# 8, 3, 3 and 4 dummy matmuls ahead of the bank waits of graph 0's input tiles and first projection

## The chip, the cores and the metric

The kernel runs on the 8 cores of one Trainium2 chip. There are 16 independent graphs; each core computes two of them and talks to no other core. The time is that of the slowest core, in microseconds on the device. Cores 0 to 3 lie on one die, cores 4 to 7 on the other. All cores run the same program on different graphs.

## The reference

For each graph of 512 nodes with 384 features, and an adjacency matrix of 512 x 512, the reference is:

```python
h = jnp.maximum(_layernorm(x), 0.0)
x = x + attention(h, adj)        # 12 heads of 32: softmax(q k^T / sqrt(32) + beta*adj, masked where adj == 0) v
h = jnp.maximum(_layernorm(x), 0.0)
x = x + digcn(h, adj)            # 2 layers: u = h h^T / sqrt(384), a = softmax(u), a*adj renormalised,
return x                         #   upper part times h Wl, diagonal times h Ws, lower part times h Wr, layernorm, relu
```

## The kernel before

Each core handles graph 0 and graph 1 of its own. A graph is cut into 4 tiles of 128 nodes (k or t = 0 to 3). The engines run in parallel, each through its own list of steps. The list is written by hand: the table SLOTS gives each step (a kind, a graph b, a number k) a slot, and every engine takes its steps in the order of the slots, shifted by a few lags. TensorE therefore works through its steps strictly in that order, and a step that waits holds up everything behind it.

The start of graph 0 goes like this. Loads of x, of weights and of adjacency rows are issued from SyncE and ScalarE. Each tile of x is normalised on VectorE (steps `la` and `lb`: statistics on L762 and L764, then xn on L778; the inverse root in between is two small instructions on GpSimd, L940 and L943). TensorE turns the normalised tile (step `h1`, L455: three transposes into one PSUM bank). ScalarE makes the high half (L653) and VectorE the low half (L812) of `h1_t`, as two f16 parts; the latter increments `emptied["h1"]`, which also says that the bank is free. Beside this, the weights are scaled and split: the first 128 columns of Wq and Wk by ScalarE (L691) and VectorE (L919), all of Wv by GpSimd (step `wv`: L948, L950, L952).

Then TensorE runs `qk` 0 and 1 (L449), the first projections of queries and keys: `qk` 0 in four spans of 128 nodes with 9 matmuls each, since it can start once three tiles are there, and `qk` 1 with 9 matmuls of 512 columns. After them come `v` 0 and 1 (L449, 9 matmuls of 384 columns each), and then scores, transposes of probabilities, products with v and the later stages, with work of several kinds between each other to the end.

The pieces `h1` and early `qk`, `v` share two PSUM banks, 6 and 7, in turn. `take_bank` (L432) makes a piece wait until the piece that had the bank before it has been read: `h1` 0 and 1 wait for nothing, `h1` 2 waits for `emptied["h1"]` of tile 0, `h1` 3 for that of tile 1, `qk` 0 for that of tile 2, `qk` 1 for that of tile 3. The data wait of `h1` k is on `ln_out` of tile k.

`warm` (L573) issues dummy matmuls of 128 x 128 by 512 columns in f16 from the constant `tri` into bank 0, whose content is later overwritten; nothing reads it, and nobody waits for the semaphore `warmed`. Twelve of them stand at the start of TensorE's program (WARM_FIRST), and one stands in `h1` 1, 2 and 3 each, behind the bank wait and ahead of the data wait (WARM_BETWEEN).

VectorE's order in this stretch is: statistics of tiles 2 and 3, xn of tiles 1 and 2, low half of h1 tile 0, Wq's low half (L919), low half of tile 1, xn of tile 3, Wk's low half (L919), low halves of tiles 2 and 3.

Of the kernel before, what the change touches and what calls it, by code (L numbers as in the profile page):

```python
# [57 lines left out]
def w_mix(layer, mat):  # L58
    return 3 + MATS * layer + mat
# [20 lines left out]
SCORE_BANKS, TURN_BANKS, SIDE_BANKS = (0, 1), (2, 3), (6, 7)  # L80
# [2 lines left out]
AHEAD = 2  # L83
EXP_AHEAD = 0

WARM_FIRST, WARM_BETWEEN = 12, 1

# [154 lines left out]
def build(nc, x, adj, weights, rows, cols, beta, heads, out):  # L244
    ctx = ExitStack()
    with ctx:
        def sb(name, shape, dt=F32):
            return ctx.enter_context(nc.sbuf_tensor(name, shape, dt))

        def sem(name):  # L250
            return ctx.enter_context(nc.semaphore(name))
# [28 lines left out]
        tri = sb("tri", [P, 2, 2, P], F16)  # L280
# [16 lines left out]
        ps = ctx.enter_context(nc.psum_tensor("ps", [P, 8, N], F32))  # L297
# [19 lines left out]
        warmed = sem("warmed")  # L317
# [47 lines left out]
        def nodes(t):  # L365
            return slice(P * t, P * t + P)
# [44 lines left out]
        def wait_taken(eng, i, n):  # L411

            for vector in range(2):
                if takes(i, n, vector):
                    eng.wait_ge(pt_ready[vector], takes(i, n, vector))
# [15 lines left out]
        def _(pe):  # L431
            def take_bank(kind, b, k):  # L432

                bank, before = BANKS[kind, b, k]
                if before == "wide":
                    pe.wait_ge(masked, UNITS)
                elif before == "scores":
                    pe.wait_ge(masked, B * UNITS)
                elif before == "turned":
                    wait_taken(pe, B - 1, UNITS - 1)  # L440
                elif before:
                    pe.wait_ge(emptied[before[0]], PER[before[0]] * before[1] + before[2] + 1)
                return ps[:, bank, :]

            def split_product(dst, left, right, chunks):
                last = None
                terms = [(c, a, b) for c in chunks for a, b in SPLITS]
                for n, (c, a, b) in enumerate(terms):
                    last = nc.tensor.matmul(dst, left(c, a), right(c, b), start=(n == 0),  # L449
                                            stop=(n == len(terms) - 1))  # L450
                return last

            def turn(dst, src, tiles):
                for j in tiles:
                    last = nc.tensor.transpose(dst[:, nodes(j)], src(j), ident[:, :])  # L455
                return last

            def piece(kind, b, k):
                dst = take_bank(kind, b, k)
                if kind in ("h1", "xt"):  # L460

                    norm = LN1 if kind == "h1" else LN2 if k < T else CTX
                    if (kind, b) == ("h1", 0) and k:
                        warm(WARM_BETWEEN)
                    pe.wait_ge(ln_out[norm], T * b + k % T + 1)
                    last = turn(dst, lambda c: xn[:, k % T, nodes(c)], range(C))
                elif kind == "qk":
# [6 lines left out]
                    for span in [nodes(t) for t in range(T)] if (b, k) == (0, 0) else [slice(0, N)]:  # L474
                        pe.wait_ge(emptied["h1"], T * b + span.stop // P)
                        last = split_product(dst[:, span], lambda c, a: w16[:, WQ + k % 2, c, a, nodes(k // 2)],
                                             lambda c, a: h1_t[:, a, c, span], range(C))
                elif kind == "v":
                    pe.wait_ge(emptied["h1"], T * b + k + 1)
                    if b == 0 and k == 0:  # L480
                        pe.wait_ge(w_lo[WV], 1)
                    last = split_product(dst[:, 0:D], lambda c, a: h1_t[:, a, c, nodes(k)],
                                         lambda c, a: w16[:, WV, c, a, :], range(C))
                elif kind == "pv":
# [5 lines left out]
                    for c in range(T):  # L490
                        for g in range(G):
                            last = nc.tensor.matmul(dst[HD * g:HD * g + HD, 0:P],  # L492
                                                    v_nat[:, c, P * m + HD * g:P * m + HD * g + HD],
                                                    pt[:, (UNITS * b + G * k + g) % PT_RING, nodes(c)], start=(c == 0),
                                                    stop=(c == T - 1), tile_position=(0, HD * g))
                elif kind == "ot":
                    pe.wait_ge(emptied["pv"], STEPS * b + k + 1)
                    last = nc.tensor.transpose(dst[:, 0:P], o_t[:, k % 2, :], ident[:, :])  # L498
                elif kind == "u":
# [3 lines left out]
                    for c in range(C):  # L503
                        for a, bb in SPLITS:
                            last = nc.tensor.matmul(dst[:, P * t:N], ht[:, a, c, nodes(t)], ht[:, bb, c, P * t:N],  # L505
                                                    start=(c == 0 and a == bb), stop=(c == C - 1 and a == 1))
                    if t > 0:
                        pe.wait_ge(emptied["u"], PER["u"] * b + k)
                        last = turn(dst, lambda j: u_sb[:, j, nodes(t)], range(t))
                elif kind == "pr":  # L510
                    layer, t, mat = k // (MATS * T), k % (MATS * T) // MATS, k % MATS
                    pe.wait_ge(emptied["xt"], PER["xt"] * b + T * layer + t + 1)
                    if b == 0:
                        pe.wait_ge(mix_lo, MATS * layer + MATS)
                    last = split_product(dst[:, 0:D], lambda c, a: ht[:, a, c, nodes(t)],
                                         lambda c, a: w16[:, w_mix(layer, mat), c, a, :], range(C))
                elif kind == "wt":
                    wait_both(pe, u_norm, ACT_DIVIDES, PER["wt"], b, k)
                    last = turn(dst, lambda j: u_sb[:, k % T, nodes(j)], range(T))
                else:  # L520
# [8 lines left out]
                    for side, c in terms:  # L529
                        for a, bb in SPLITS:  # L530
                            lhs = wd[:, side, a, t, :] if c == t else wt[:, a, c, nodes(t)]
                            last = nc.tensor.matmul(dst[:, 0:D], lhs, h16[:, side, bb, c, :], start=(n == 0),  # L532
                                                    stop=(n == 3 * len(terms) - 1))
# [39 lines left out]
            def warm(count):  # L573

                for _ in range(count):
                    last = nc.tensor.matmul(ps[:, SCORE_BANKS[0], :], tri[:, 0, 0, :],
                                            tri[:, :, :, :].rearrange("p s a q -> p (s a q)"), start=True, stop=True)
                last.then_inc(warmed, 1)

            pe.wait_ge(tri_made, 2)  # L580
            warm(WARM_FIRST)
            pe.wait_ge(made, 4)
            for n in SLOT_RANGE:
                if 0 <= n + AHEAD < UNITS and (n + AHEAD) % G == 0:
                    group_scores(n + AHEAD)
                elif UNITS <= n + AHEAD < B * UNITS:
                    scores(n + AHEAD - UNITS)
                for s in ORDER["pe"].get((n, False), ()):
                    piece(*s)
                if 0 <= n - 1 < B * UNITS:  # L590
                    turn_probs(*divmod(n - 1, UNITS))
                for s in ORDER["pe"].get((n, True), ()):
                    piece(*s)
# [536 lines left out]
```

## Time and profile before

| | us |
|---|---|
| median of 3 runs | 306.69 |
| lowest and highest | 305.04, 306.9 |
| the profiled execution: its time | 307.64 |
| the profiled execution: span of its slowest core | 305.8 |
| spans of its eight cores | 301.8 to 305.8 |
| TensorE busy on that core | 286.7 (94%) |
| VectorE, ScalarE, GpSimd busy | 247.0, 180.8, 143.6 |

The span goes from a core's first to its last instruction; the time of the execution also has what lies around it, here 1.84 us. The trace holds all eight cores. The granted clock of TensorE is given as a share of 2.4 GHz: 1.00 is 2.4 GHz, 0.50 is 1.2 GHz. In the table of engines PE is TensorE's matmuls, PEld its weight loads, DVE VectorE, ACT ScalarE, POOL GpSimd.

### The profile page before, as it was taken

The numbers are of one execution on the slowest core, as the hardware profiler recorded it, in microseconds if no ns is written. First come the engines' busy times: TensorE is split into PE (matmuls) and PEld (weight loads), VectorE is DVE, ScalarE is ACT, GpSimd is POOL, SyncE is SP. The second block draws the span as 40 slices with busy tenths as digits, with TensorE's granted clock in tenths as the row PEclk, the third lists the DMA queues.
The fourth block names the chain that finished last, engine by engine and source line by source line (L and its number), as shares of the span: only waits on it lengthen the run. The fifth ranks groups of instructions, "written<-read, shape, count | busy, mean of one in ns | idle before, by whom it ended". The sixth has DMA issues, their size and how long they took to land.

```text
span 305.8 us, 7236 instructions; the slowest of 8 cores (301.8 to 305.8 us)
## 1 busy us (share of the span) xinstructions
PE 286.7 (94%) x2566; PEld 190.8 (62%) x2566; DVE 247.0 (81%) x686; ACT 180.8 (59%) x433; POOL 143.6 (47%) x190
## 2 busy tenths in 40 slices
PE   6499999999999999999999999999989989999990
PEld 2274666656577775767777676776755656666650
DVE  2837899978888885798989798869787699958796
ACT  1433999999989783479647784865624361215510
POOL 4599670271593658125223214616286122631563
PEclk9669999999999999999999999999999999999996
DMA  6990002037536990040000000040010000000002
GB/s 148 295 294 19 1 6 76 2 113 197 161 105 188 278 210 6 3 133 4 5 0 2 0 3 1 2 115 24 32 48 29 0 0 2 0 3 1 2 0 103
DMA packets 13795, 20.00 MB, mean 65 GB/s; under 512 B 1344, under 2 KB 10816, under 8 KB 13632
## 3 DMA queue, kind: packets, MB, share of 16 engines
q1 hardware_dynamic: 12352, 18.09, 20.3%
q10 hardware_dynamic: 1408, 1.45, 1.8%
q8 instruction: 21, 0.34, 0.5%
q14 instruction: 14, 0.11, 0.1%
HBM read 16.39 MB, written 3.15 MB: 64 GB/s over the span
## 4 chain that ended last, share of the span: by engine, by line
PE 82%; DVE 11%; DMA 2%; issue 2%; POOL 1%; ACT 1%; SPq 0%; DVEq 0%; ACTq 0%
PE ps L449 31%; PE ps L455 20%; PE ps L532 10%; PE ps L492 7%; PE ps L505 6%; PE ps L560 3%; PE ps L547 3%; DMA x_res<-in_x 2%; DVE ln_st L762 1%; PE ps L498 1%; DVE u_sb L851 1%; DVE xn L908 1%; DVE xn L778 1%; DVE xn L781 1%; DVE sp L721 1%
## 5 line engine op out<-in xcount | busy, mean ns | idle before, releaser
L449 PE MATMUL ps<-w,ht 128*128 128x384 f16 x432 | 75.9, 326 | 0.0
L601 ACT ACTIVATE sp<-sp,neg_max 128x512 f32<-128x512 f32 x96 | 69.0, 720 | 6.2 <-DVE neg_max L721 6.1
L721 DVE CUSTOM_DVE_ANT_0 sp<-ps,maskb 128x512 f32<-128x512 f32 x96 | 64.5, 685 | 8.2 <-PE ps L547 4.9
L613 ACT ACTIVATE pt<-ps 128x512 f32<-128x512 f32 x81 | 47.9, 592 | 17.9 <-PE ps L455 16.5
L449 PEld LDWEIGHTS ps<-w,ht 128*128 128x128 f16 x432 | 42.1, 98 | 25.8 <-DVE ht L812 0.3
L455 PE MATMUL ps<-ident,sp 128*128 128x128 f32 x384 | 57.1, 276 | 0.7 <-issue 0.5
L455 PEld LDWEIGHTS ps<-ident,sp 128*128 128x128 f32 x384 | 44.6, 141 | 13.0 <-issue 6.6
L989 POOL TENSOR_TENSOR h<-hf,h 128x384 f16<-128x384 f32 x32 | 30.1, 949 | 46.2 <-ACT h L676 46.1
L1002 POOL TENSOR_TENSOR x_res<-x_res,o_n 128x128 f32<-128x128 f32 x24 | 11.8, 496 | 51.2 <-DVE o_n L841 51.0
L449 PE MATMUL ps<-h_t,w 128*128 128x512 f16 (+1 forms) x135 | 27.4, 365 | 1.0 <-DVE h_t L812 1.0
L532 PE MATMUL ps<-h,wt 128*128 128x384 f16 x144 | 26.7, 326 | 0.0
L492 PE MATMUL ps<-pt,v_nat 128*32 128x128 f32 x768 | 25.1, 275 | 0.0
L634 ACT ACTIVATE u_sb<-u_sb,u_neg 128x512 f32<-128x512 f32 x16 | 11.4, 712 | 20.0 <-PE ps L455 20.0
L676 ACT ACTIVATE h<-hf 128x384 f16<-128x384 f32 x32 | 16.1, 517 | 11.6 <-DVE hf L890 11.6
L492 PEld LDWEIGHTS ps<-pt,v_nat 128*32 128x32 f32 x768 | 19.7, 109 | 4.8 <-issue 4.2
L943 POOL TENSOR_TENSOR ln_rs<-ln_ve,minus_half 128x1 f32<-128x1 f32 x32 | 20.8, 651 | 2.7
L505 PE MATMUL ps<-ht 128*128 128x512 f16 (+3 forms) x144 | 21.6, 299 | 0.0
L940 POOL TENSOR_SCALAR ln_ve<-ln_mv 128x1 f32<-128x1 f32 x32 | 8.3, 259 | 27.5 <-DVE ln_mv L764 26.6
L890 DVE SCALAR_TENSOR_TENSOR hf<-ps,row_t 128x384 f32<-128x384 f32 x32 | 17.4, 552 | 4.7 <-PE ps L449 3.9
L449 PEld LDWEIGHTS ps<-h_t,w 128*128 128x128 f16 x135 | 13.6, 113 | 11.0 <-DVE h_t L812 1.4
L851 DVE TENSOR_SCALAR_CACHE_REDUCE u_sb<-ps 128x512 f32<-128x512 f32 x16 | 11.1, 691 | 11.4 <-PE ps L505 6.0
L969 POOL TENSOR_SCALAR hs<-maskb 128x512 f32<-128x512 f32 x7 | 14.5, 2066 | 11.2 <-issue 9.7
(94 smaller groups left out, 491.9 us busy)
## 6 DMA issues: line engine op xcount, KB each, us to landing
u_sb<-in_weights SPq DMA_DIRECT2D x4, 576.0 KB, 9.1
adj_mix<-in_adj SPq DMA_DIRECT2D x2, 1024.0 KB, 7.3
row_t<-in_rows SPq DMA_DIRECT2D x1, 1920.0 KB, 17.4
adj_mix<-in_weights SPq DMA_DIRECT2D x3, 576.0 KB, 5.1
q_pack<-heads SPq DMA_DIRECT2D x12, 128.0 KB, 5.2
k_pack<-heads SPq DMA_DIRECT2D x12, 128.0 KB, 3.6
out<-x_res SPq DMA_DIRECT2D x8, 192.0 KB, 1.9
maskb<-in_adj SPq DMA_DIRECT2D x4, 256.0 KB, 10.1
```

Of the source, the lines that this page charges most:

```text
L449: last = nc.tensor.matmul(dst, left(c, a), right(c, b), start=(n == 0), stop=(n == len(terms) - 1))
L455: last = nc.tensor.transpose(dst[:, nodes(j)], src(j), ident[:, :])
L492: last = nc.tensor.matmul(dst[HD * g:HD * g + HD, 0:P], v_nat[:, c, P * m + HD * g:P * m + HD * g + HD], pt[:, (UNITS * b + G * k + g) % P ...
L505: last = nc.tensor.matmul(dst[:, P * t:N], ht[:, a, c, nodes(t)], ht[:, bb, c, P * t:N], start=(c == 0 and a == bb), stop=(c == C - 1 and ...
L532: last = nc.tensor.matmul(dst[:, 0:D], lhs, h16[:, side, bb, c, :], start=(n == 0), stop=(n == 3 * len(terms) - 1))
L601: nc.scalar.activation(sp[:, r, :], sp[:, r, :], ACT.Exp, bias=neg_max[:, n:n + 1], scale=-1.0, accum_out=z_att[:, n:n + 1]).then_inc(expe ...
L613: nc.scalar.activation(pt[:, (UNITS * i + n) % PT_RING, :], ps[:, TURN_BANKS[n % 2], :], ACT.Copy).then_inc(pt_ready[0], 1)
L676: nc.scalar.activation(h16[:, mat, 0, t, :], hf[:, mat, :], ACT.Copy).then_inc(pr_hi, 1)
L721: nc.vector.tensor_tensor_reduce(sp[:, r, :], ps[:, bank, :], maskb[:, t, :], -SCORE_SCALE, BIG, ALU.add, ALU.min, neg_max[:, n:n + 1]).th ...
L890: nc.vector.scalar_tensor_tensor(out=hf[:, mat, :] if mat < 2 else hs[:, t, :], in0=src[:, 0:D], scalar=1.0 / W_SCALE, in1=row_t[:, b_mix( ...
L943: nc.gpsimd.tensor_tensor(ln_rs[:, norm, t:t + 1], ve, minus_half[:, :], ALU.pow).then_inc(ln_inv[norm], 1)
L989: nc.gpsimd.tensor_tensor(h16[:, mat, 1, t, :], hf[:, mat, :], h16[:, mat, 0, t, :], ALU.subtract).then_inc(pr_lo, 1)
```

## The change

The single dummies behind the bank waits of `h1` 1, 2 and 3 go. In their place stand 0, 8, 3 and 3 dummies ahead of the bank waits of `h1` 0 to 3 of graph 0, and 4 ahead of that of graph 0's `qk` 0. Together 18 dummies stand where there were 3. Each dummy now increments `warmed`, where before the last of each call did.

```diff
-WARM_FIRST, WARM_BETWEEN = 12, 1
+WARM_FIRST, WARM_TURNS, WARM_FOLD = 12, (0, 8, 3, 3), 4
 
             def piece(kind, b, k):
+                if (kind, b) == ("h1", 0):
+                    warm(WARM_TURNS[k])
+                elif (kind, b, k) == ("qk", 0, 0):
+                    warm(WARM_FOLD)
                 dst = take_bank(kind, b, k)
                 if kind in ("h1", "xt"):
 
                     norm = LN1 if kind == "h1" else LN2 if k < T else CTX
-                    if (kind, b) == ("h1", 0) and k:
-                        warm(WARM_BETWEEN)
                     pe.wait_ge(ln_out[norm], T * b + k % T + 1)
 
             def warm(count):
 
                 for _ in range(count):
-                    last = nc.tensor.matmul(ps[:, SCORE_BANKS[0], :], tri[:, 0, 0, :],
-                                            tri[:, :, :, :].rearrange("p s a q -> p (s a q)"), start=True, stop=True)
-                last.then_inc(warmed, 1)
+                    nc.tensor.matmul(ps[:, SCORE_BANKS[0], :], tri[:, 0, 0, :],
+                                     tri[:, :, :, :].rearrange("p s a q -> p (s a q)"),
+                                     start=True, stop=True).then_inc(warmed, 1)
```

## Rows read from the trace of the kernel before

**Rows 1.** The cores: span and mean granted TensorE clock of three of them.

```profile
core 0: 305.1 us, clock 0.984
core 1: 305.8 us, clock 0.974
...
core 3: 301.8 us, clock 0.992
```

**Rows 2.** The page: chain that ended last on core 1, shares of the span.

```profile
PE 82%; DVE 11%; DMA 2%; issue 2%; POOL 1%; ACT 1%; SPq 0%; DVEq 0%; ACTq 0%
```

**Rows 3.** Stretches of core 6: limits, length, busy time of each engine, clock, DMA.

```profile
10.39:15.33 4.94, 3.48 (x11) 1.76 (x12) 4.89 (x8) 2.07 (x6) 3.90 (x5) 0.50 0.97 305
15.33:21.61 6.28, 6.28 (x46) 4.86 (x47) 1.84 (x3) 1.42 (x2) 5.83 (x5) 0.61 0.99 329
21.61:305.80 284.19, 271.98 (x2495) 182.23 (x2493) 236.50 (x667) 175.05 (x422) 129.40 (x166) 0.99 0.17 51
```

**Rows 4.** Timeline of TensorE, core 6: start, length, instruction, idle before and releaser.

```profile
7.55 0.38 PE L576 MATMUL ps<-tri 128*128 128x512 f16 x1
10.39 0.90 PE L455 MATMUL ps<-ident,xn 128*128 128x128 f32 x3 [2.46 <-DVE xn L778]
...
13.45 0.90 PE L455 MATMUL ps<-ident,xn 128*128 128x128 f32 x3 [0.37 <-DVE xn L778]
15.33 6.44 PE L449 MATMUL ps<-h_t,w 128*128 128x128 f16 x45 [0.98 <-DVE h_t L812]
```

**Rows 5.** Stretches of core 3, same columns as rows 3.

```profile
12.98:17.28 4.30, 4.13 (x46) 2.84 (x47) 1.85 (x3) 1.63 (x4) 4.06 (x4) 1.00 0.95 276
17.28:301.80 284.52, 271.96 (x2494) 182.18 (x2494) 237.40 (x667) 175.18 (x422) 133.44 (x169) 0.99 0.18 57
```

**Rows 6.** Timeline of TensorE, core 3: both projections, then the v product.

```profile
12.98 4.13 PE L449 MATMUL ps<-h_t,w 128*128 128x128 f16 x45 [0.39 <-DVE h_t L812]
17.28 3.09 PE L449 MATMUL ps<-w,h_t 128*128 128x384 f16 x18 [0.17 <-POOL w L952]
```

**Rows 7.** Timeline of VectorE, core 6: low halves of Wq, xn tile 3, Wk.

```profile
11.27 0.55 DVE L919 SCALAR_TENSOR_TENSOR w<-pt,w 128x384 f16<-128x384 f32 x1
...
12.32 1.07 DVE L778 TENSOR_SCALAR xn<-x_res,ln_mv,ln_rs 128x384 f32<-128x384 f32 x1
13.31 1.49 DVE L919 SCALAR_TENSOR_TENSOR w<-pt,w 128x384 f16<-128x384 f32 x1
```

**Rows 8.** Timeline of GpSimd, core 6: the first two steps of Wv.

```profile
12.03 1.15 POOL L948 TENSOR_SCALAR u_sb<-u_sb 128x1152 f32<-128x1152 f32 x1 [0.74 <-DMA u_sb<-in_weights]
13.25 1.14 POOL L950 CAST w<-u_sb 128x1152 f16<-128x1152 f32 x1
```

**Rows 9.** Timeline of core 1, VectorE and GpSimd: low half of tile 1, xn 3, Wv.

```profile
11.76 0.56 DVE L812 SCALAR_TENSOR_TENSOR h_t<-ps,h_t 128x384 f16<-128x384 f32 x1
12.22 1.15 POOL L948 TENSOR_SCALAR u_sb<-u_sb 128x1152 f32<-128x1152 f32 x1 [1.03 <-DMA u_sb<-in_weights]
12.23 1.36 DVE L778 TENSOR_SCALAR xn<-x_res,ln_mv,ln_rs 128x384 f32<-128x384 f32 x1
```

**Rows 10.** Timeline of weight loads, core 1: one of the twelve first dummies.

```profile
3.62 0.15 PEld L576 LDWEIGHTS ps<-tri 128*128 128x128 f16 x1 [0.28 <-issue]
```

**Rows 11.** Chain of waits in order of time, core 1: nine matmuls of 512 columns.

```profile
33.12 1.94 PE ps L449 x9
```

**Rows 12.** Timeline of TensorE, core 0: tile 0, its dummy, tile 1, the projections.

```profile
7.89 0.83 PE L455 MATMUL ps<-ident,xn 128*128 128x128 f32 x3
8.53 0.41 PE L576 MATMUL ps<-tri 128*128 128x512 f16 x1
9.89 0.55 PE L455 MATMUL ps<-ident,xn 128*128 128x128 f32 x3 [0.95 <-DVE xn L778]
...
14.48 6.18 PE L449 MATMUL ps<-h_t,w 128*128 128x128 f16 x45 [0.98 <-DVE h_t L812]
```

**Rows 13.** Stretches of core 0, same columns as rows 3.

```profile
9.89:14.48 4.59, 2.66 (x12) 1.32 (x12) 4.58 (x8) 2.07 (x6) 3.92 (x5) 0.73 1.01 319
```

## The prediction

> **What bounds the kernel now.** I read the cores first: core 1 ends at 305.8 with a mean granted clock of 0.974, core 3 at 301.8 with 0.992 [rows 1]. The chain that ended last is 82% TensorE [rows 2], so a core that starts its TensorE work later ends later. The stretches show where the cores part. On core 6, also at 305.8, TensorE has the v product's first matmul at 21.61, and 284.19 us remain to the end [rows 3]; on core 3 it comes at 17.28, and 284.52 us remain [rows 5]. The remainder is the same within 0.33 us, so the start, up to the v product, makes up the 4 us between them, and what a core gains there it keeps.
>
> Two things make core 6's start long. First, the clock: it is 0.50, that is 1.2 GHz, from 10.39 to 15.33 and for most of the projections (mean 0.61) [rows 3]. It fell while TensorE waited 2.46 us for xn of tile 1, after one dummy at 7.55 [rows 4]. The 45 matmuls of `qk` 0 and 1 take 6.28 us to the v product's first [rows 3]; on core 3, at 1.00, they take 4.13 [rows 5, 6]. Second, VectorE: xn of tile 3 takes 1.07 and Wk's low half 1.49, where Wq's took 0.55 [rows 7]. Both lie over GpSimd's steps on Wv and end 0.2 to 0.4 us after the step that they lie over (13.39 after 13.18, 14.80 after 14.39) [rows 7, 8]. `qk` 0 then waits for VectorE, whose low half of tile 2 frees its bank: TensorE idles 0.98 us, up to 15.33 [rows 4]. The change is about the first thing and cannot touch the second directly.
>
> **The price of a dummy.** At 1.2 GHz: one weight load of 0.15 and a pause of 0.28, so 0.43 each [rows 10]. At 2.4 GHz nine matmuls of the same 512 columns take 1.94, so 0.216 each [rows 11].
>
> **Part by part, on core 6.** *The eight ahead of `h1` 1.* They begin where the one did, at 7.55, and end at 7.55 + 8 x 0.216 = 9.28. xn of tile 1 lets `h1` 1 start at 10.39, so 1.11 us of the wait are left as cover; they cost nothing. At 1.2 GHz they would end at 10.99, 0.60 late. I take the first: the single dummy there took 0.38 with its tail [rows 4], less than 0.43.
>
> *`h1` 1 to 3 and the threes.* With the clock kept, three transposes take 0.55, as on core 0 [rows 12], and not 0.90 [rows 4]. `h1` 1 ends at 10.94, three dummies (0.65) at 11.59, `h1` 2 at 12.14, three more at 12.79. `h1` 3 can't start before xn of tile 3, which ends at 13.39 [rows 7]; 0.60 us are left as cover. At 0.43 they would be two times 1.29, with the transposes at 0.90: 10.39 + 0.90 + 1.29 + 0.90 + 1.29 = 14.77, 1.4 late.
>
> Does the earlier end of `h1` 1 and 2 help? Tile 1's low half stands on VectorE behind Wq's, which ends at 11.82 whatever TensorE does [rows 7]; xn of tile 3 can come some 0.1 us earlier and still finds GpSimd's step, begun at 12.03 [rows 8]. I count nothing. The bound on the gain is what GpSimd's steps cost VectorE, under the rivals.
>
> *The four ahead of `qk` 0.* `h1` 3 runs from 13.45 to 14.00, the four to 14.86. The bank comes free at 15.33: 0.47 us of cover. At 1.2 GHz: 13.45 + 0.90 + 1.72 = 16.07, 0.74 late. On core 3 `qk` 0 had waited only 0.39 [rows 6], so four dummies of 0.86 make it up to 0.47 late; 0.17 of that lies in the wait for Wv before the v product [rows 6]. The rest, 0.3 us, falls on a core that ends 4 us before the slowest.
>
> *The projections.* `qk` 0 still starts at 15.33, but at 2.4 GHz: 4.13 in place of 6.28, so 2.15 us less [rows 3, 5]. The first v matmul comes at 19.46.
>
> *The rest.* The increments of `warmed` have no waiter. No load, no queue and no other engine's step is moved. The dummies write bank 0, which TensorE itself fills later, in its own order.
>
> **The sum.** Core 6 ends at 19.46 + 284.19 = 303.65 or, with core 3's remainder, at 303.98 [rows 3, 5]: 1.8 to 2.15 less than 305.8. I take 1.9, nearer core 3's, since a core with an early start had the longer remainder. Core 1, with the same span and clock, I take to go like it. Core 0 saves 6.18 - 4.13 = 2.05 in the projections; its eight dummies begin at 8.53 and end at 10.26, where `h1` 1 could go at 9.89 [rows 12], so at most 0.37 is given back: 305.1 to at most 303.4. So core 6 or 1 stays the slowest, at 303.9. The profiled execution, 307.64, would be 305.7. The median of the runs lies 0.95 below that execution and has the same start to go through; from it, 306.69 - 1.9 = 304.8.
>
> **Rule against row.** Core 0's clock was 1.00 at 9.89 and its mean to 14.48 is 0.73 [rows 13], so it fell 2.1 us later, at 12.0 (2.1 at 1.00 and 2.5 at 0.50), though no wait ahead of that was over 0.95 us. The Trainium skill (TensorE: Matmul & The Clock Gate, section HAM oscillation) puts the fall down to one long wait between bursts; by it the waits left on core 6, none over 1.11, could not cost the clock, and the sum would be the 1.9. The trace doesn't agree on core 0, and by its rows waits of this size can still cost the clock: that is the second rival.
>
> **The rivals.** *GpSimd's hold on VectorE goes too: 303.1.* On core 1 xn of tile 3 started at 12.23, and GpSimd's step at 12.22 [rows 9]; a start 0.1 earlier would have xn first. All cores would then begin like core 3 and end near 302.1 (301.8 and the 0.3 above): 3.7 less, 303.0 to 303.1. For it: core 3, and the 0.01 us on core 1. Against it: core 6, where GpSimd was 0.29 ahead [rows 7, 8], and the slowest core counts. The Trainium skill (SBUF — State Buffer, section SBUF: two separate sides) says that VectorE and GpSimd share a pair of ports, which the first to start holds for its whole instruction. That agrees with the ends in rows 7 and 8 and would make core 1 alone jump by this.
>
> *The clock falls all the same: 306.6.* On core 6 waits of 1.11, 0.60 and 0.47 are left, where there were 2.46, 0.37 and 0.98, and core 0 lost its clock over a wait of 0.95 and shorter ones. For it: that. Against: between them now stand 14 dummies and three tiles, where core 0 had two single dummies and two tiles. If it falls before `h1` 3, the projections keep their 6.28 and the four dummies come 0.74 late: 0 to 0.7 us more than before. If it falls only within the projections, part of the 2.15 is saved: up to 1 less. So 305.7 to 307.4; middle 306.6.
>
> *Slower: the eight run at 1.2 GHz.* This needs a core whose clock is still 1.2 GHz when tile 0's transposes end. Core 0 is near it: those took 0.83 at 7.89, against 0.55 for tile 1's, and the dummy behind them 0.41 [rows 12]. Were its clock to rise later, the eight would end at 8.53 + 3.44 = 11.97 and, all at 1.2 GHz, `h1` 1 at 12.80, three at 14.09, `h1` 2 at 14.92, three at 16.21, `h1` 3 at 17.04, four at 18.76: `qk` 0 is 4.3 late. If the projections then run at 2.4 GHz, core 0 ends at 305.1 + 4.3 - 2.05 = 307.35, 1.55 above 305.8, so 308.2; if not, at 309.4, so 310.3. It decides from the point where core 0's `qk` 0 is 2.75 late: the 2.05 that the projections give back and the 0.7 that core 0 ends ahead of core 6. Against it: the clock had risen on core 6 by 7.55 and on core 0 at about 8.53, and with the eight TensorE works on without a pause.
>
> **Chances.** Clock kept, VectorE's delay stays: 0.62, and its own range is 304.0 to 305.6. GpSimd's hold goes too: 0.08. The clock falls all the same: 0.21. Slower: 0.09. The predicted time is the likeliest's, 304.8. The range, 303.2 to 306.9, takes in the likeliest, and of the clock that falls all but its late end; it leaves out most of the first rival and the slower one, under 0.2 together. A measurement of this kernel tells about 1% from no change, here 3.07 us. Faster by more (below 303.6): the first rival and a little of the likeliest, 0.12. Slower by more (above 309.8): half of the last rival, 0.05. Within: 0.83.
>
> **What would show it.** Right: on every core the clock at 1.00 from tile 0 to the end of the projections, 45 matmuls in 4.1 us, the first v matmul at or before 19.7 on the slowest core, 284.2 to 284.6 us behind it, and eight dummies that end before `h1` 1's data. Wrong: a stretch at 0.50 between 10 and 20 us on the slowest core; `h1` 1 released by its dummies, not by VectorE; a first v matmul that waits for Wv or a bank; a remainder over 285.

## The result, and the profile after

The changed kernel is a little faster: 305.44 us median of 21 runs (304.72 to 306.11), beside 307.27 of the kernel before on the same chip. The ratio is 0.9958, 95% interval 0.9941 to 0.9976, which is 1.3 us (0.7 to 1.8) of 307.27. The ratios are not quotients of the medians, here and below; the two medians lie 1.8 us apart. Executions in which a whole die ran at a lower clock are left out of every ratio here. The forecast was 304.8, 1.9 us less, in a range of 303.2 to 306.9.

The profiled execution took 305.45, its spans are 301.3 to 303.7. The spans and mean clocks of three cores after, beside [rows 1]:

```profile
core 0: 301.3 us, clock 0.991
core 1: 303.7 us, clock 0.993
core 2: 302.5 us, clock 0.990
```

No core is below 0.990; before, two of eight stood at 0.974. Core 1 is the slowest now. Its stretches have the same columns as [rows 3]: the wait for tile 1, then up to the first projection, both projections, and the rest:

```profile
7.15:10.24 3.09, 1.89 (x11) 0.69 (x8) 1.73 (x5) 0.49 (x1) 0.89 (x2) 1.00 0.97 271
10.24:15.12 4.88, 3.59 (x19) 1.81 (x20) 4.30 (x8) 2.37 (x7) 2.76 (x4) 1.00 1.01 296
15.12:19.09 3.97, 3.97 (x46) 2.91 (x47) 1.37 (x3) 1.42 (x2) 3.80 (x3) 1.00 0.99 320
19.09:303.70 284.61, 272.10 (x2495) 182.15 (x2493) 236.57 (x667) 175.08 (x422) 132.07 (x169) 0.99 0.18 54
```

The clock column is 1.00 where [rows 3] had 0.50 and 0.61. The projections take 3.97 to v's first matmul, where they took 6.28; the rest takes 284.61, against 284.19. The column reads 1.00 also ahead of 7 us, where the first twelve dummies come 0.43 us apart [rows 10]; there the lengths of the instructions tell more than the column. TensorE's timeline on core 1 answers to [rows 4]:

```profile
7.15 1.89 PE L578 MATMUL ps<-tri 128*128 128x512 f16 x8
10.24 0.55 PE L455 MATMUL ps<-ident,xn 128*128 128x128 f32 x3 [1.20 <-DVE xn L780]
...
13.32 0.52 PE L455 MATMUL ps<-ident,xn 128*128 128x128 f32 x3 [0.87 <-DVE xn L780]
13.68 1.03 PE L578 MATMUL ps<-tri 128*128 128x512 f16 x4
15.12 4.13 PE L449 MATMUL ps<-h_t,w 128*128 128x128 f16 x45 [0.42 <-DVE h_t L814]
```

On this core the eight, the second threes and the four end inside a wait (tile 2 comes right behind the first threes, as forecast): 1.20 us are left before tile 1, 0.87 before tile 3, 0.42 before the first projection. All three waits are for VectorE. Ahead of tile 3 VectorE had itself waited 0.56 us for ScalarE, ahead of Wq's low half. In the last wait is GpSimd's hold, as in [rows 7, 8]; on core 1 it now falls on Wk's low half alone:

```profile
11.76 0.56 DVE L921 SCALAR_TENSOR_TENSOR w<-pt,w 128x384 f16<-128x384 f32 x1 [0.56 <-ACT w L693]
12.70 0.47 DVE L780 TENSOR_SCALAR xn<-x_res,ln_mv,ln_rs 128x384 f32<-128x384 f32 x1
13.09 1.51 DVE L921 SCALAR_TENSOR_TENSOR w<-pt,w 128x384 f16<-128x384 f32 x1
...
13.04 1.15 POOL L950 TENSOR_SCALAR u_sb<-u_sb 128x1152 f32<-128x1152 f32 x1 [1.90 <-DMA u_sb<-in_weights]
14.27 1.33 POOL L952 CAST w<-u_sb 128x1152 f16<-128x1152 f32 x1
```

On six of the eight cores the four do not end inside a wait. On core 6 VectorE's low half of tile 2 is done at 13.28, and the projections start behind the dummies at 13.71, some 0.4 us later:

```profile
12.73 0.55 DVE L814 SCALAR_TENSOR_TENSOR h_t<-ps,h_t 128x384 f16<-128x384 f32 x1
12.84 1.03 PE L578 MATMUL ps<-tri 128*128 128x512 f16 x4
...
13.71 4.12 PE L449 MATMUL ps<-h_t,w 128*128 128x128 f16 x45
```

These six cores end 1.0 to 2.4 us before the slowest.

### The profile page after: what moved, and what is told of

The parts are those of the page before. It is cut to its first block, busy times and chain, and to the rows that moved or that the text cites. A ratio compares the mean times of both kernels' runs of the same rounds, so it can differ in the third digit from the quotient of the medians.

```text
span 303.7 us, 7268 instructions; the slowest of 8 cores (301.3 to 303.7 us)
## 1 busy us (share of the span) xinstructions
PE 285.9 (94%) x2581; PEld 189.4 (62%) x2581; DVE 245.8 (81%) x686; ACT 180.6 (59%) x433; POOL 143.1 (47%) x190
## 4 chain that ended last, share of the span: by engine, by line
PE 79%; DVE 10%; DMA 3%; POOL 3%; issue 2%; ACT 1%; SPq 0%; DVEq 0%; ACTq 0%
PE ps L449 29%; PE ps L455 20%; PE ps L534 11%; PE ps L494 7%; PE ps L507 6%; PE ps L562 3%; PE ps L549 3%; DMA pt<-in_weights 3%; POOL ln_rs L945 1%; PE ps L500 1%; DVE u_sb L853 1%; DVE xn L910 1%; DVE hf L892 1%; DVE ln_st L764 1%; DVE xn L783 1%
## 5 line engine op out<-in xcount | busy, mean ns | idle before, releaser
L449 PE MATMUL ps<-h_t,w 128*128 128x512 f16 (+1 forms) x135 | 25.2, 337 | 0.4 <-DVE h_t L814 0.4
L534 PEld LDWEIGHTS ps<-h,wt 128*128 128x128 f16 x144 | 14.0, 98 | 8.6
L603 ACT ACTIVATION_READ_ACCUMULATOR sp<-sp,neg_max 128x1 f32 x96 | 19.0, 197 | 0.0
```

The source lines that it names most:

```text
L603: nc.scalar.activation(sp[:, r, :], sp[:, r, :], ACT.Exp, bias=neg_max[:, n:n + 1], scale=-1.0, accum_out=z_att[:, n:n + 1]).then_inc(expe ...
```

## Experiments

The theory: the dummies pay by keeping TensorE at 2.4 GHz up to the projections, and cost nothing while they end inside a wait. The rivals: the gain comes from the dummies having left the path of the transposes; the count or the place is of no matter; or what sets the slowest core is GpSimd's hold or late loads. For each run, the lines quoted under its code cut say what was expected of it before it was measured.

Beside the ratios, every execution gives a mean clock for each core. In the profiles of the kernel before, of the changed kernel and of the kernel without dummies, the cores that kept 1.00 through the first 20 us of the column have means of 0.990 and more, those that lost it 0.988 or less. So "clock lost" below counts the core executions with a mean of 0.989 or less, over all executions that the ratios use. A short loss can escape this count: in the second profile of 1, 3, 3; 4 core 7 stood at 0.50 from 11 to 14 us and has a mean of 0.990.

| dummies (h1 1, 2, 3; qk 0) | clock lost | ratio to before |
|---|---|---|
| before: 1, 1, 1; 0, behind the bank waits | 407 of 712 | 1 |
| none | 72 of 80 | 1.0003 |
| 1, 1, 1; 4 | 43 of 96 | 0.9983 |
| 8, 1, 1; 0 | 21 of 80 | 0.9955 |
| 1, 3, 3; 4 | 2 of 72, 11 of 80 | 0.9974, 0.9946 |
| 8, 3, 3; 4 (the change) | 0 of 320 | 0.9958, 0.9954, 0.9936 |
| the same, behind the bank waits | 3 of 80 | 1.0001 |
| 16, 3, 3; 4 | 4 of 96 | 1.0042 |

**No dummies.**

```diff
+WARM_FIRST, WARM_TURNS, WARM_FOLD = 12, (0, 0, 0, 0), 0
```

> No dummy after the first twelve. Clock theory (the dummies pay only by keeping TensorE at 2.4 GHz): the granted clock falls to 0.50 near 10 us on every core and the 45 matmuls of the two projections take 5.3 to 6.5 us, v's first matmul on the slowest core at 21.5 to 22; ratio to before 0.999 to 1.004. Rival (the old single dummies only stood in the way of the transposes, and their going is the gain): tiles 1 to 3 come 0.2 to 0.4 us earlier and the ratio is 0.996 to 0.999.

Measured: 307.37 us against 306.59, ratio 1.0003 (0.9973 to 1.0033). Seven of the eight profiled cores lost the clock; 45 matmuls took 5.2 to 6.7 us on those, 4.13 on the eighth. The slowest, core 3, by stretches (wait for tile 1, tiles, projections):

```profile
7.49:10.51 3.02, 0.49 (x5) 0.25 (x3) 1.74 (x5) 1.01 (x2) 0.89 (x2) 0.99 0.97 277
10.51:15.54 5.03, 2.67 (x9) 1.50 (x10) 4.98 (x8) 2.07 (x6) 3.90 (x5) 0.50 0.94 292
15.54:21.98 6.44, 6.44 (x46) 4.91 (x47) 2.00 (x3) 1.42 (x2) 5.99 (x5) 0.60 0.99 324
```

It is core 6 of [rows 3] again, with v's first matmul at 21.98. The rival that the old dummies stood in the way finds no support: without any, nothing is gained. This run alone does not settle it, since the clock was also lost more often (72 of 80, against 116 of 240 before on that chip), which could hide a small gain. The next run bounds it.

**Only the four.**

```diff
+WARM_FIRST, WARM_TURNS, WARM_FOLD = 12, (0, 1, 1, 1), 4
```

> 1, 1, 1 and 4 dummies ahead of the bank waits. If the last gap, ahead of the first projection, is the one that decides: mean clock under 0.99 in under a tenth of the core executions, ratio 0.994 to 0.998. If the work between tiles 1 and 3 decides: under 0.99 in a quarter to a half of them, ratio 0.997 to 1.001.

Measured: 307.21 against 307.81, ratio 0.9983 (0.9961 to 1.0005); the clock is lost in nearly half of the core executions, both as the second branch expected. The single dummies stand here ahead of the bank waits, where the kernel before has them behind; this and the four together bring 0.17%, 0.39% at the interval's far end, and no gain is shown. TensorE on the slowest core, 2, shows why the four alone bring little:

```profile
10.09 0.55 PE L455 MATMUL ps<-ident,xn 128*128 128x128 f32 x3 [2.33 <-DVE xn L780]
...
13.26 0.88 PE L455 MATMUL ps<-ident,xn 128*128 128x128 f32 x3 [1.40 <-DVE xn L780]
13.93 1.91 PE L578 MATMUL ps<-tri 128*128 128x512 f16 x4
15.64 4.49 PE L449 MATMUL ps<-h_t,w 128*128 128x128 f16 x45
```

The clock was lost ahead of tile 3. The four then take 1.91 and not 1.03, and end without a wait behind them, so they themselves set the start of the projections, some 0.6 us after VectorE's low half of tile 2. That is the case of the prediction's "0.74 late". The clock is back early in the projections: 4.49 for the 45 matmuls.

**Only the eight.**

```diff
+WARM_FIRST, WARM_TURNS, WARM_FOLD = 12, (0, 8, 1, 1), 0
```

> 8, 1, 1 and 0 dummies, placed as in the changed kernel. If the eight alone hold the clock: 45 matmuls in 4.1 us on all cores, ratio 0.994 to 0.998 as for the whole change. If the later waits need their own: the fall moves from 10 us to 12 to 15.5 us on cores where GpSimd holds VectorE, 45 matmuls there take 5 to 6.3 us, v's first matmul on the slowest core after 20.5, ratio 0.998 to 1.001.

Measured: 305.81 against 306.59, ratio 0.9955 (0.9925 to 0.9986), so the ratio went the first way; the second happens on single cores. (The medians alone would give 0.9975, and by medians the next set, without the eight, is the faster of the two on this chip, so these two are not ranked.) In the profile six cores kept the clock, core 0 lost it at 12 to 13 us, and core 2, the slowest at 305.2, at about 15.5, behind these two waits:

```profile
13.18 0.52 PE L455 MATMUL ps<-ident,xn 128*128 128x128 f32 x3 [1.62 <-DVE xn L780]
14.97 5.76 PE L449 MATMUL ps<-h_t,w 128*128 128x128 f16 x45 [1.27 <-DVE h_t L814]
```

The eight take the loss from 116 of 240 to 21 of 80; what stays comes on cores that wait for VectorE again later, where the threes and the four stand.

**The threes and the four without the eight, twice.**

```diff
+WARM_FIRST, WARM_TURNS, WARM_FOLD = 12, (0, 1, 3, 3), 4
```

> 1, 3, 3 and 4 dummies, placed as in the changed kernel. If the wait for tile 1 is what costs the slowest cores their clock: a fall near 10 us on the cores that wait over 2 us for tile 1, where threes and fours then run at 0.43 us each, 45 matmuls in 4.5 to 6.3 us, ratio 0.998 to 1.002. If the threes and the four suffice: ratio 0.994 to 0.998.

> 1, 3, 3 and 4 dummies once more, beside the changed kernel. If the eight are needed on the cores that wait long for tile 1: a fifth or more of the core executions have a mean clock under 0.99, the median is 0.5 to 1.5 us above that of the changed kernel. If the threes and the four hold the clock by themselves, as on all cores of its first profile: under a twentieth of the core executions below 0.99, the median within 0.3 us of the changed kernel's.

Measured: 305.46 against 306.59, ratio 0.9974 (0.9944 to 1.0004), and on another chip 305.85 against 307.81, 0.9946 (0.9920 to 0.9973), beside the changed kernel's 305.55 and 0.9936 (0.9912 to 0.9960) there. The second time neither branch came out as written: 11 of 80 lost the clock, and the median lies 0.30 us above the changed kernel's. The first profile has every core at 1.00, the second three of eight at 0.50 for a while. Core 1 of the first, then core 4 of the second, TensorE:

```profile
10.70 0.55 PE L455 MATMUL ps<-ident,xn 128*128 128x128 f32 x3 [2.90 <-DVE xn L780]
```

```profile
10.39 0.90 PE L455 MATMUL ps<-ident,xn 128*128 128x128 f32 x3 [2.23 <-DVE xn L780]
11.09 1.49 PE L578 MATMUL ps<-tri 128*128 128x512 f16 x3
...
14.39 1.03 PE L578 MATMUL ps<-tri 128*128 128x512 f16 x4
15.38 4.13 PE L449 MATMUL ps<-h_t,w 128*128 128x128 f16 x45
```

On core 4 the clock is gone at tile 1, the threes run at 1.2 GHz without a pause, and it is back ahead of tile 3: the projections take 4.13. What remains of the loss is the threes' own length. On top of the others a gain in time by the eight is not shown (305.55 and 305.85 on one chip, intervals overlapping); with them no core execution is counted as lost.

**The same dummies behind the bank waits.**

```diff
+                dst = take_bank(kind, b, k)
                 if (kind, b) == ("h1", 0):
                     warm(WARM_TURNS[k])
                 elif (kind, b, k) == ("qk", 0, 0):
                     warm(WARM_FOLD)
-                dst = take_bank(kind, b, k)
```

> The same 8, 3, 3 and 4 dummies, but each set behind the bank wait of its piece. Clock theory with the cover counted in the prediction: the clock stays at 1.00, but the four come after the bank is free and lie on the path: the projections start 0.85 us later on the slowest core, 45 matmuls still in 4.1 us; gain smaller by 0.85 of 306 us, ratio 0.997 to 1.000. Rival (where the dummies stand is of no matter): ratio as for the change, 0.994 to 0.998.

Measured: 306.14 against 306.59, ratio 1.0001 (0.9963 to 1.0039). The gain is not to be seen, and the clock is kept in all but 3 of 80 core executions. Core 6, TensorE:

```profile
14.62 1.04 PE L578 MATMUL ps<-tri 128*128 128x512 f16 x4 [1.12 <-DVE h_t L814]
15.50 4.12 PE L449 MATMUL ps<-h_t,w 128*128 128x128 f16 x45
```

The bank came free at 14.6; the four then push the projections to 15.50, 0.88 later. The profile bears out that the four lie on the path there. The ratio is less sharp: in three of the ten executions one core lost its clock and was the slowest (308.58 to 308.93), the other seven took 305.15 to 306.70, and the interval overlaps that of the change. So how much of the missing gain is the place, and how much those three executions, is not shown.

**Sixteen for the eight, beside the change.**

```diff
+WARM_FIRST, WARM_TURNS, WARM_FOLD = 12, (0, 16, 3, 3), 4
```

> The changed kernel again, to stand beside the next runs on one chip. Both theories: ratio to before 0.994 to 0.998, the clock at 1.00 through the projections on all cores.

> 16 dummies for the eight. By the prices of the prediction they end at 10.4 to 12 us, 8 x 0.216 = 1.73 us later than the eight. Theory: `h1` 1 is then released by its dummies and not by VectorE on every core, 0.3 to 1.5 us late; the first projection comes 0.2 to 1.0 us later on cores without GpSimd's hold, and hardly later where the hold sets it; ratio to before 0.996 to 1.000. Rival (the dummies are free at any count): ratio as for the changed kernel.

Measured: the change 305.77 against 307.44, ratio 0.9954 (0.9927 to 0.9980); with sixteen 308.19, ratio 1.0042 (1.0014 to 1.0070). That is 2.4 us over the changed kernel, well past what was expected. Core 0, VectorE and GpSimd, then TensorE:

```profile
13.45 1.40 DVE L780 TENSOR_SCALAR xn<-x_res,ln_mv,ln_rs 128x384 f32<-128x384 f32 x1
14.77 2.73 DVE L921 SCALAR_TENSOR_TENSOR w<-pt,w 128x384 f16<-128x384 f32 x1
...
13.49 1.14 POOL L952 CAST w<-u_sb 128x1152 f16<-128x1152 f32 x1
14.72 2.37 POOL L954 TENSOR_TENSOR w<-u_sb,w 128x1152 f16<-128x1152 f32 x1
```

```profile
8.47 3.62 PE L578 MATMUL ps<-tri 128*128 128x512 f16 x16
11.92 0.49 PE L455 MATMUL ps<-ident,xn 128*128 128x128 f32 x3
...
18.03 4.13 PE L449 MATMUL ps<-h_t,w 128*128 128x128 f16 x45 [1.65 <-DVE h_t L814]
```

The dummies end at 11.92 with no wait left, as priced. The expectation left out what is late next: VectorE's low half of tile 1, and with it xn of tile 3, come after GpSimd has begun Wv; xn of tile 3 then lies over one of GpSimd's steps and Wk's low half over the next, the longest. Six of eight cores were held, in the changed kernel's three profiles two, two and none. On the slowest core the first projection starts at 18.03, against 15.55 in the changed kernel's profile on this chip: a delay of 1.7 us became 2.5.

**GpSimd waits for VectorE.**

```diff
                 pool.wait_ge(wv_loaded, 16)
+                pool.wait_ge(w_lo[WK], 1)
```

> The changed kernel with one more wait: GpSimd begins its work on Wv only after VectorE has made Wk's low half. Theory (what is left on the slowest core is GpSimd's hold on VectorE): xn of tile 3 takes 0.47 and Wk's low half 0.55 on every core, the projections start at 12.3 to 14 us on all, and v's first matmul waits for Wv, which ends up to 1 us later: first v matmul at 17 to 18.3 on all cores, slowest span 302.3 to 303, ratio to before 0.991 to 0.995, 0.002 to 0.004 under the changed kernel. Rival (late x loads set the slowest core, and the hold is hidden): spans and ratio as for the changed kernel.

Measured: 305.63, ratio 0.9945 (0.9920 to 0.9971), beside the changed kernel's 305.77 and 0.9954. xn of tile 3 and Wk's low half take 0.47 and 0.55 to 0.56 on all eight cores, so the hold is gone. Yet the spans are not better: the slowest is 304.2, not under 303. On that core (5) ScalarE got Wq late, and VectorE stood behind it:

```profile
11.69 0.52 ACT L693 ACTIVATE w<-pt 128x384 f16<-128x384 f32 x1 [3.94 <-DMA pt<-in_weights]
```

The ratio lies in the expected range, but only 0.0009 under the changed kernel's, where 0.002 to 0.004 was expected; that and the spans are nearer to the rival. With the hold gone Wv ends later (on core 5 v's first matmul comes 4.23 us after the first projection, not 3.95), and in this profile a late load of Wq sets the slowest core.

**Wv made by ScalarE and VectorE, with the change and without.**

```diff
-put("wv", 0, -83.9)
+put("wx", 0, -24.2)
...
+                elif kind == "wx":
+                    act.wait_ge(wv_loaded, 16)
+                    nc.scalar.activation(w16[:, WV, :, 0, :], staged(WV), ACT.Copy,
+                                         scale=W_SCALE).then_inc(w_hi[WV], 1)
...
+                elif kind == "wx":
+                    dve.wait_ge(w_hi[WV], 1)
+                    nc.vector.scalar_tensor_tensor(out=w16[:, WV, :, 1, :], in0=staged(WV), scalar=W_SCALE,
+                                                   in1=w16[:, WV, :, 0, :], op0=ALU.mult,
+                                                   op1=ALU.subtract).then_inc(w_lo[WV], 1)
...
-                elif kind == "wv":
-                    split_weight(WV)
```

> The changed kernel with Wv's two halves made by ScalarE and VectorE, after tile 3's halves, and not by GpSimd. If GpSimd's hold on VectorE is what is left: xn of tile 3 and Wk's low half take 0.47 and 0.55 on every core, Wv is ready by 17.5 us, first v matmul at 16.5 to 18, slowest span 301.5 to 302.8, ratio 0.989 to 0.994. Rival: GpSimd's masks, now earlier, hold VectorE in the same place, and the ratio is that of the changed kernel, 0.994 to 0.998.

> The changed kernel on the chip of the next three runs. Ratio to before 0.994 to 0.998; no core execution with a mean clock under 0.99.

> The kernel before (single dummies) with Wv's halves made by ScalarE and VectorE. If the clock and GpSimd's hold are two separate costs of the slowest core: the hold's 0.9 us goes here as well, and the clock is still lost on many cores: ratio 0.995 to 0.999, mean clock under 0.99 in a fifth to a half of the core executions. If the hold is what makes the waits in which the clock falls: the clock is kept nearly everywhere and the ratio is 0.991 to 0.995, as with both.

Measured with the change: 304.86, ratio 0.9926 (0.9902 to 0.9950), 0.9 us under the changed kernel's 305.77 on the same chip; spans 301.5 to 303.1, and the clock lost in 0 of 88 core executions. Without the change: 305.94 against 307.81, ratio 0.9945 (0.9925 to 0.9965), the clock lost in 54 of 96. On the slowest core of the first, 4, VectorE has its short times and still some time to spare for Wv:

```profile
12.56 0.47 DVE L784 TENSOR_SCALAR xn<-x_res,ln_mv,ln_rs 128x384 f32<-128x384 f32 x1
12.95 0.55 DVE L930 SCALAR_TENSOR_TENSOR w<-pt,w 128x384 f16<-128x384 f32 x1
...
15.30 1.36 DVE L804 SCALAR_TENSOR_TENSOR w<-u_sb,w 128x1152 f16<-128x1152 f32 x1 [0.49 <-ACT w L627]
```

So taking Wv off GpSimd is a gain of its own: it leaves the clock about as often lost as before (54 of 96, against 140 of 224 on that chip) and still brings 0.55%, more than expected. Whether the two gains add up in full is not shown (0.46% and 0.55% alone, 0.74% together, each to about a quarter of a percent, on two chips). Nor is it shown that all of it is the hold: the edit also changes when Wv is ready and when GpSimd starts its masks, and in the run before, the hold was gone and the time hardly moved. This version, with both, has the lowest median here.

## Why the prediction was right, and where its size was off

**The place and the mechanism.** The clock is at 1.00 to the end of the projections on every profiled core. 45 matmuls take 4.13, as said. (The sum set these 4.13, the length of the group, against 6.28, the time to v's first matmul; like with like it is 3.97 against 6.28, so 2.31 less and not 2.15.) v's first matmul on the slowest core is at 19.09, forecast 19.46; the rest 284.61, forecast 284.19 to 284.52; the span 303.7, forecast 303.9. The kernel without dummies, and the eight and the four alone, show that the gain follows the clock: where it was lost in the profile without dummies, 45 matmuls took 1.1 to 2.5 us more. Over three chips, the cores of the kernel before with a lost clock had mean spans of 303.5 to 303.9, the others 302.3 to 302.4. Those 1.2 to 1.5 us are not all the clock's, since a core that waits longer starts later as well. The gain is above all one of the slowest core: on the two chips where the cores of both kernels are on record, the span of the slowest core fell by 1.4 and 1.9 us in the mean, the span over all cores by 0.3 and 0.5.

**The cover.** 1.11, 0.60 and 0.47 us were forecast as left over, 1.20, 0.87 and 0.42 were measured, on the slowest core. The dummies cost nothing there, and behind the wait (0.88 late) or at sixteen (no wait left) they do. On cores with a shorter wait they cost something in the changed kernel too, as forecast for core 3 (up to 0.47 late): the 0.4 us of the six cores above. In the changed kernel's third profile all eight cores, the slowest (302.9) among them, start the projections right behind the four.

**The step that was mis-sized.** Most of the 0.64 us between the forecast 304.8 and the measured 305.44 lies in the base: 306.69 was the median of three executions, and the 21 on that chip, these three among them, have 307.27. The gain itself, 1.9, was measured as 1.3 (0.7 to 1.8) by the ratio, and as 1.4 and 2.0 on two other chips, so it was rather high. The step behind it is the last line of the sum, which took the profiled execution's 1.9 off the median since it "has the same start to go through". It does not always in size: that execution had two cores at a mean clock of 0.974, and a mean of 0.980 or less comes in 28 of 89 executions of the kernel before on three chips, though its slowest core had lost the clock in 86 of the 89. In it GpSimd also held VectorE on five of eight cores; in the profiles of the kernel without dummies and of those with fewer it was one or two. How much each of these took off the 1.9 is open.

**The rivals.** *The clock falls all the same* did not happen in any of 320 core executions. It was rightly feared of a smaller set: with the eight alone it fell on core 2 behind waits of 1.62 and 1.27, and on core 0 in one of 0.65 that came after one of 1.33. *Slower, by the eight at 1.2 GHz* did not happen either; core 3 and core 7 of the profile were near it, with tile 0's transposes at 0.85 and 0.78, and `h1` 1 came right behind its dummies there. By these lengths the sign "1.00 from tile 0" does not hold on those two. Sixteen showed how it would have gone. *GpSimd's hold goes too* came half true: two of eight cores were held, one of them the slowest. Whether that is the order of the loads or the change is open, with one profile of the kernel before. Moving Wv off GpSimd was worth 0.9 us, only making it wait 0.1.

**The two rules.** By the Trainium skill (TensorE: Matmul & The Clock Gate, section HAM oscillation) one long wait between bursts of matmuls loses the clock. The runs don't agree that the length of the wait decides: with 1, 3, 3 and 4 core 1 kept it over a wait of 2.90, and with 1, 1, 1 and 4 core 2 kept it over 2.33 and lost it in the next one, of 1.40. What else decides isn't settled here. By the Trainium skill (SBUF — State Buffer, section SBUF: two separate sides), some VectorE instructions share a pair of ports with GpSimd's, and the first to start holds them. The traces agree: with GpSimd's work on Wv late or gone, the two VectorE instructions take 0.47 and 0.55 on all cores, else up to 1.44 and 2.73.

## What to carry to other kernels

Dummies that hold TensorE's clock belong ahead of the wait, in a number that ends inside it on the cores that end last; behind the wait the four came 0.88 us late on the slowest core, and no gain was measured. Before adding more, ask what the transposes that would be late release: here one delay let GpSimd start ahead of VectorE. And before a gain is worked out from one profiled execution, and taken off a median of three, look at more executions: how often their slowest core is as slow as the one in the profile, and where their median lies.

## What the runs showed of the hardware that was not expected

The clock's fall differs from core to core and from execution to execution: the kernel before lost it in 407 of 712 core executions, with one program, and the longest wait alone does not say on which. On a core that had lost it, it came back while the dummies ran without a pause (1, 3, 3 and 4, core 4: 0.90 for tile 1 at 10.39, 0.49 for tile 3 at 14.06). And the rest of the kernel takes little notice of the start: 284.6 to 285.1 us from v's first matmul to the end on the eight cores of the changed kernel, whether that came at 16.3 or at 19.1.
